# Softmax row sums from a column of ones in the value products

### What does this kernel compute?

```
scores = einsum('bhqd,bhkd->bhqk', q, k) * attn_scale
scores = where(causal, scores, -inf)
probs = softmax(scores, axis=-1)          # exp(scores - max) / row sum
out = einsum('bhqk,bhkd->bhqd', probs, v) # v = nkv @ w_dv, nkv: 64 latent values per key
```

### What does the change do?

The latent values get a 65th column: 1.0 beside the high part and 0.0 beside the low part, set once by GpSimd. The product of the probabilities with them is then 65 columns wide for each part (130 for the high probabilities, 65 for the low ones), and its last column is the row sum. The exponentials no longer accumulate; the reciprocal reads the row sum from the summed output, and stands behind the output sum of the same head.

```diff
--- before.py
+++ after.py
@@ -1137,8 +1137,9 @@
         ms_eps = sb("ms_eps", [P, TPB, 2])
         rrms = sb("rrms", [P, TPB, 2])
         lat = sb("lat", [P, 2, 3 * P])
-        v16 = sb("v16", [P, TPB, 2 * RKV], F16)
-        o_raw = sb("o_raw", [P, 2, NOWN, RKV])
+        VW = RKV + 1
+        v16 = sb("v16", [P, TPB, 2, VW], F16)
+        o_raw = sb("o_raw", [P, 2, NOWN, VW])
 
 
         kq = sb("kq", [P, 2 * S + 4 * QN], F32R)
@@ -1151,7 +1152,6 @@
         q_raw = sb("q_raw", [P, 2, QN])
         half_min = sb("half_min", [P, 2])
         neg_max = sb("neg_max", [P, 2, NOWN])
-        row_sum = sb("row_sum", [P, 2, NOWN])
         r_sum = sb("r_sum", [P, 2, NOWN])
         FIRST = TPB
         BLOCKS = TPB + HALF
@@ -1176,7 +1176,7 @@
         q_done, q_copied, q_hi_done, q_lo_done = (sem(n) for n in ("q_done", "q_copied", "q_hi_done", "q_lo_done"))
 
         s_done, max_done, exp_done = ([sem(f"{n}{i}_done") for i in range(NOWN)] for n in ("s", "max", "exp"))
-        half_min_done = sem("half_min_done")
+        half_min_done, ones_done = sem("half_min_done"), sem("ones_done")
         pt_done, p_hi_done, p_lo_done = sem("pt_done"), sem("p_hi_done"), sem("p_lo_done")
         pv_done, r_sum_done, o_summed, o_kept = (sem(n) for n in ("pv_done", "r_sum_done", "o_summed", "o_kept"))
         ot_done, ot_hi_done, ot_lo_done, y_done, x_added = (sem(n) for n in (
@@ -1237,8 +1237,8 @@
 
             def split_values(i):
                 pool.wait_ge(lat_done, LATS * (i + 1))
-                nc.gpsimd.tensor_tensor(v16[:, order[i], RKV:2 * RKV], lat[:, i % 2, 2 * P:2 * P + RKV],
-                                        v16[:, order[i], 0:RKV], ALU.subtract).then_inc(v_lo_done, 1)
+                nc.gpsimd.tensor_tensor(v16[:, order[i], 1, 0:RKV], lat[:, i % 2, 2 * P:2 * P + RKV],
+                                        v16[:, order[i], 0, 0:RKV], ALU.subtract).then_inc(v_lo_done, 1)
 
             def head_lo(h):
                 pool.wait_ge(mh_hi_done, h + 1)
@@ -1264,10 +1264,12 @@
 
                 pool.wait_ge(o_summed, h + 1)
                 pool.wait_ge(r_sum_done, h + 1)
-                nc.gpsimd.tensor_tensor(o[:, :, h * RKV:(h + 1) * RKV], o_raw[:, h % 2, :, :],
+                nc.gpsimd.tensor_tensor(o[:, :, h * RKV:(h + 1) * RKV], o_raw[:, h % 2, :, 0:RKV],
                                         r_sum[:, h % 2, :].unsqueeze(2).to_broadcast([P, NOWN, RKV]), ALU.mult
                                         ).then_inc(o_kept, 1)
 
+            for n, counts in enumerate((1.0, 0.0)):
+                nc.gpsimd.memset(v16[:, :, n, RKV:VW], counts).then_inc(ones_done, 1)
             inverse_deviation(L, pool, norm, [OWN[1]], 1, 1)
             for i in range(TPB):
                 rms(i)
@@ -1309,7 +1311,7 @@
                     scaled(dst[:, 0:RQ], 0, RQ, 0, nq_scaled)
                 scaled(dst[:, 2 * P:2 * P + RKV], RQ, RKV, 1, lat_done)
                 nc.vector.tensor_copy(dst[:, 2 * P + RKV:3 * P], src[:, RQ + RKV:PROJ]).then_inc(lat_done, 1)
-                scaled(v16[:, t, 0:RKV], RQ, RKV, 1, lat_done)
+                scaled(v16[:, t, 0, 0:RKV], RQ, RKV, 1, lat_done)
 
             def latents_lo(i):
                 t, src = order[i], turned_b[i % 2]
@@ -1356,18 +1358,15 @@
                                         p_hi[:, h % 2, blocks, :], ALU.subtract).then_inc(p_lo_done, 1)
 
             def invert_sums(h):
-                for e in exp_done:
-                    dve.wait_ge(e, h + 1)
-                if h >= 2:
-                    dve.wait_ge(o_kept, h - 1)
-                nc.vector.reciprocal(r_sum[:, h % 2, :], row_sum[:, h % 2, :]).then_inc(r_sum_done, 1)
+                dve.wait_ge(o_summed, h + 1)
+                nc.vector.reciprocal(r_sum[:, h % 2, :], o_raw[:, h % 2, :, RKV]).then_inc(r_sum_done, 1)
 
             def sum_output(h):
                 dve.wait_ge(pv_done, NOWN * (h + 1))
                 if h >= 2:
                     dve.wait_ge(o_kept, h - 1)
-                nc.vector.tensor_reduce(o_raw[:, h % 2, :, :], o_b[:, 0:NOWN * 2 * RKV].rearrange(
-                    "p (t s n) -> p t n s", t=NOWN, n=RKV), AX_X, ALU.add).then_inc(o_summed, 1)
+                nc.vector.tensor_reduce(o_raw[:, h % 2, :, :], o_b[:, 0:NOWN * 2 * VW].rearrange(
+                    "p (t s n) -> p t n s", t=NOWN, n=VW), AX_X, ALU.add).then_inc(o_summed, 1)
 
             for tiles in ([OWN[1]], rest):
                 for t in tiles:
@@ -1403,17 +1402,17 @@
                 probs_lo(h - 1, 0)
                 if h >= 2:
                     sum_output(h - 2)
+                    invert_sums(h - 2)
                 whole_half(h)
                 masked_half(h, 1)
                 probs_lo(h - 1, 1)
                 masked_half(h, 0)
                 probs_lo(h - 1, 2)
-                invert_sums(h - 1)
             for g in range(GROUPS):
                 probs_lo(H - 1, g)
-            invert_sums(H - 1)
             for n in range(NOWN):
                 sum_output(H - NOWN + n)
+                invert_sums(H - NOWN + n)
                 dve.wait_ge(ot_hi_done, n + 1)
                 nc.vector.tensor_tensor(ot_lo[:, n, 0:KO - 1, :], turned_early(n), ot_hi[:, n, 0:KO - 1, :], ALU.subtract
                                         ).then_inc(ot_lo_done, 1)
@@ -1493,8 +1492,7 @@
                 src = s_b[i]
                 at = slice(first_block[i] * P, (first_block[i] + len(groups_of[i]) * PER) * P)
                 nc.scalar.activation(probs[:, h % 2, at].rearrange("p (a w) -> p a w", w=BANK), src, ACT.Exp,
-                                     scale=-1.0, bias=neg_max[:, h % 2, i:i + 1], accum_out=row_sum[:, h % 2, i:i + 1]
-                                     ).then_inc(exp_done[i], 1)
+                                     scale=-1.0, bias=neg_max[:, h % 2, i:i + 1]).then_inc(exp_done[i], 1)
 
             def probs_hi(h, i):
                 for g in groups_of[i]:
@@ -1633,14 +1631,16 @@
                     pe.wait_ge(o_summed, h)
                 else:
                     pe.wait_ge(absorbed.c_lo_done, absorbed.NG)
-                dst = o_b[:, i * 2 * RKV:(i + 1) * 2 * RKV]
+                    pe.wait_ge(ones_done, 2)
+                dst = o_b[:, i * 2 * VW:(i + 1) * 2 * VW]
                 last = len(groups_of[i]) * PER - 1
                 for k in range(last + 1):
                     if k % PER == 0:
                         pe.wait_ge(p_lo_done, group(h, groups_of[i][k // PER]) + 1)
 
-                    for n, (pr, w) in enumerate(((p_hi, 2 * RKV), (p_lo, RKV))):
-                        mm = nc.tensor.matmul(dst[:, 0:w], pr[:, h % 2, first_block[i] + k, :], v16[:, k, 0:w],
+                    for n, (pr, w) in enumerate(((p_hi, 2), (p_lo, 1))):
+                        mm = nc.tensor.matmul(dst[:, 0:w * VW], pr[:, h % 2, first_block[i] + k, :],
+                                              v16[:, k, 0:w, :].rearrange("p s n -> p (s n)"),
                                               start=(k == 0 and n == 0), stop=(k == last and n == 1))
                 mm.then_inc(pv_done, 1)
```

### What does the profiler show before the change?

How to read it: one execution, slowest core, us unless ns; L and a number is a source line. 1 busy time by engine, 2 the same in 40 slices (tenths; PEclk the granted TensorE clock), 3 DMA queues, 4 the chain that set the end, 5 groups by cost and what they waited for, 6 DMA issues and landing times.

```text
span 244.5 us, 4774 instructions; the slowest of 8 cores (240.5 to 244.5 us)
## 1 busy us (share of the span) xinstructions
PE 226.8 (93%) x1715; PEld 198.4 (81%) x1715; DVE 168.1 (69%) x424; ACT 132.5 (54%) x285; POOL 86.9 (36%) x156
## 2 busy tenths in 40 slices
PE   6789992888999999999999899999999999999995
PEld 5569881777788888796886789988899988789794
DVE  3555378697667356658698688788888788885453
ACT  2445570354643323244564777776777776783252
POOL 4317596064010002601657354445554443201100
PEclk9799997799999999999999999999999999999999
DMA  6976683000797000000000000000000000000001
GB/s 148 235 212 169 150 193 68 0 1 3 218 222 249 0 3 0 1 0 4 0 0 3 1 3 0 3 1 0 3 3 0 4 1 0 4 3 0 0 3 43
DMA packets 23095, 11.92 MB, mean 49 GB/s; under 512 B 12704, under 2 KB 23072, under 8 KB 23072
## 3 DMA queue, kind: packets, MB, share of 16 engines
q1 hardware_dynamic: 23072, 11.62, 18.6%
HBM read 11.36 MB, written 0.26 MB: 48 GB/s over the span
## 4 chain that ended last, share of the span: by engine, by line
PE 16%; DVE 15%; issue 13%; ACT 8%; DVEq 0%; POOLq 0%; POOL 0%
DVE pair L1347 5%; ACT b_probs L1495 4%; DVE b_half_min L1338 4%; ACT b_p_hi L1505 3%; DVE b_o_raw L1369 2%; PE one L1700 2%; PE pair L1569 2%; PE pair L1091 2%; PE one L757 2%; PE one L1100 2%; DVE b_p_lo L1355 2%; PE one L1091 1%; PE pair L770 1%; PE pair L1616 1%; PE pair L1558 1%
## 5 line engine op out<-in xcount | busy, mean ns | idle before, releaser
L1616 PE MATMUL pair<-b_kq 128*128 128x512 f32 x144 | 41.3, 411 | 0.0
L1355 DVE TENSOR_TENSOR b_p_lo<-one,b_p_hi 128x512 f16<-128x512 f32 x48 | 33.0, 690 | 11.9 <-ACT b_p_hi L1505 11.8
L1505 ACT ACTIVATE b_p_hi<-one 128x512 f16<-128x512 f32 x48 | 26.9, 595 | 18.7 <-PE one L1627 18.7
L1495 ACT ACTIVATE b_probs<-pair,b_neg_max 128x512 f32<-128x512 f32 (+1 forms) x32 | 28.9, 902 | 0.5 <-DVE b_neg_max L1347 0.4
L1627 PE MATMUL one<-ident,b_probs 128*128 128x128 f32 x192 | 27.1, 277 | 1.0 <-ACT b_probs L1495 1.0
L1616 PEld LDWEIGHTS pair<-b_kq 128*128 128x128 f32 x144 | 24.7, 189 | 3.4
L165 POOL TENSOR_TENSOR ln_var_eps<-ln_mv,eps 128x1 f32<-128x1 f32 (+3 forms) x13 | 2.6, 199 | 62.8 <-DVE ln_mv L158 62.7
L1627 PEld LDWEIGHTS one<-ident,b_probs 128*128 128x128 f32 x192 | 21.6, 140 | 4.0 <-ACT b_probs L1495 1.5
L1643 PE MATMUL one<-b_v,b_p_hi 128*128 128x128 f16 x192 | 20.9, 221 | 0.5 <-DVE b_o_raw L1369 0.3
L1643 PE MATMUL one<-b_v,b_p_lo 128*128 128x64 f16 x192 | 19.9, 193 | 0.0
L1258 POOL CAST b_kq<-b_q_raw 128x256 fp32r<-128x256 f32 x14 | 5.6, 397 | 37.5 <-ACT b_q_raw L1486 37.5
(11 more groups left out here) (236 smaller groups left out, 632.7 us busy)
## 6 DMA issues: line engine op xcount, KB each, us to landing
wide<-in_w_proj SPq DMA_DIRECT2D x1, 2048.0 KB, 15.5
wide<-in_w_dq_nope_t SPq DMA_DIRECT2D x1, 1536.0 KB, 9.1
x_res<-in_x SPq DMA_DIRECT2D x3, 256.0 KB, 7.4
wide<-in_gate_t SPq DMA_DIRECT2D x2, 320.0 KB, 6.9
wide<-in_up_t SPq DMA_DIRECT2D x2, 320.0 KB, 4.5
wide<-in_down_t SPq DMA_DIRECT2D x1, 640.0 KB, 5.6
w_dk<-in_w_dk_nope_t SPq DMA_DIRECT2D x1, 512.0 KB, 8.7
w_dv<-in_w_dv_t SPq DMA_DIRECT2D x1, 512.0 KB, 9.8
```

The source lines that it names most:

```text
L1355: nc.vector.tensor_tensor(p_lo[:, h % 2, blocks, :], pt_b[g].rearrange("p (k n) -> p k n", n=P), p_hi[:, h % 2, blocks, :], ALU.subtract). ...
L1495: nc.scalar.activation(probs[:, h % 2, at].rearrange("p (a w) -> p a w", w=BANK), src, ACT.Exp, scale=-1.0, bias=neg_max[:, h % 2, i:i + 1 ...
L1505: nc.scalar.activation(p_hi[:, h % 2, blocks, :], pt_b[g].rearrange("p (k n) -> p k n", n=P), ACT.Copy).then_inc(p_hi_done, 1)
L1616: mm = nc.tensor.matmul(s_b[i][:, a, :], q[:, h % 2, own], keys[:, a * CH:(a + 1) * CH], start=(n == 0), stop=(n == len(terms) - 1))
```

### What were the times without the change?

| | |
|---|---|
| time, median of 3 runs | 245.11 us (245.04 to 246.5) |
| span of the profiled execution (slowest core) | 244.5 us |
| cores' spans, granted TensorE clock | 240.5 to 244.5 us, 0.979 to 0.993 |
| busy over the span | TensorE 93%, VectorE 69%, ScalarE 54%, GpSimd 36% |
| busy in 150 to 170 us (20.00 us) | TensorE 20.00, its weight loads 18.08, VectorE 16.26, ScalarE 15.59, GpSimd 9.84 |
| one head of the loop (output sum at 159.67, at 164.87) | 5.20 us |
| accumulator reads after the exponentials (L1495) | 32, mean 193 ns |
| reciprocals (L1363) | 16, mean 157 ns |

### What was predicted before the run?

The prediction took a loop over ScalarE and VectorE, 5.20 us a head, as the bound, with TensorE packed too. +0.27 - 0.14 = +0.13 us a head, over 14 heads +1.8 us: 246.9 us, range 244.9 to 249.2.

### Faster or slower?

The kernel needs nearly the same time, 0.44% more.

The changed kernel takes 246.56 us (median of 12 runs) against 245.35 us for the kernel before on the same chips (12 runs); the ratio is 1.0044, 95% interval 1.0022 to 1.0065, which is 0.5 to 1.6 us slower. One of the 12 runs after (266.59 us) shows a granted clock of 0.82 to 0.89 on four cores, and the ratio leaves such slow runs out. The profiled executions do not show the loss in their spans (244.4 us after, 244.5 before), as the first output sum comes 1.2 us earlier in the one after (142.87 against 144.08); it shows in the length of a head.

What follows compares the result with a forecast made beforehand.

Steps and rivals of the forecast that it cites:

- +0.27 us for the reciprocal: VectorE, between output sum and half minimum: sum 0.41, wait 0.03 to 0.14, reciprocal 0.10 to 0.16, replacing 0.34 us.
- -0.14 us for the accumulator read: ScalarE, second read, just before the copies: on the loop; without it copies start about 0.14 us earlier, limited by transposes.
- The read that was called free: ScalarE, first accumulator read, 0.19 us: removing it gains nothing, since the second exponential waits for VectorE's minimum.
- TensorE with hardly any slack: TensorE in the head loop: claimed to be packed too, beside the ScalarE-VectorE loop of 5.20 us a head.
- 15 ns a head: TensorE, value products: three columns added to each of 12 pairs, estimated from 85 ns for 192 columns.
- slow streaming of such widths: Slow-side rival, TensorE: products with 65 or 130 columns on odd-length rows stream more slowly; no size or separate chance given.

### Why was the prediction right?

It forecast +1.8 us (246.9 us, range 244.9 to 249.2), from +0.27 us for the reciprocal and -0.14 us for the accumulator read, 0.13 us a head. Measured: 246.56 us, 0.5 to 1.6 us above the kernel before, 0.10 us a head. The loss by the reciprocal's place was right in kind. Both terms were too large, by 0.07 and 0.04 to 0.05 us in opposite directions, and the gain was booked to the wrong one of the two reads, so that the balance is in part luck.

- **The main cause.** The change puts the reciprocal of the row sums between the output sum and the half minimum on VectorE, inside the loop of masked minimum, first exponential, transposes, copy, low part, output sum and half minimum that sets the 5.20 us of a head. With that move alone, everything else as before, a head took 5.39 us and the kernel 1.0083 of before. With the whole change but the reciprocal moved back into VectorE's idle time, a head took 5.16 us and the kernel 0.9964. So the loss is the reciprocal's place, not the column of ones.
- **The size of the reciprocal's term.** Forecast were 0.27 us of 0.20 to 0.33 (its own parts add up to 0.37 at the top: 0.41 + 0.14 + 0.16 - 0.34); measured were 0.20. The wait behind the output sum was 0.04 us (sum 164.07 to 164.49, reciprocal 164.53), the low end of what was allowed, and the half minimum follows the reciprocal's start by 0.08 us, where 0.10 to 0.16 were taken. Of the 0.20 us, 0.12 are waiting: without a dependence the next instruction starts 0.34 us after the sum, with one 0.46 us.
- **The wait between two VectorE instructions.** The Trainium skill, "VectorE: DVE Perf Modes", section "The DRAIN you can't avoid", says of eight copies in a row on VectorE that a semaphore after each costs nothing extra. The trace shows 0.12 us here for an instruction that needs the result of the one just ahead, against one that does not, so the measurement decides. The Trainium skill adds in the same section that a next instruction that is not held starts earlier. The trace of the kernel before agrees: the half minimum starts 0.07 us before the end of the sum ahead of it (165.21 against 164.87 + 0.41).
- **The read that was called free was the one on the loop.** The first of the two reads a head was said to be hidden, because the second exponential waits for VectorE's minimum. That holds for the exponential (it starts 0.04 us after the minimum's read has ended, and 0.03 us in the kernel before, where ScalarE's own read ended at the same time, 162.89), but TensorE's first transposes wait for the first exponential too, and for its read: they start 0.05 us after the end of the read in the kernel before (162.89, 162.94) and 0.05 us after the end of the exponential in the changed one (162.09, 162.14), 1.25 and 1.16 us after its start. That is 0.09 of the 0.10 us that the loop won.
- **The read that was called worth 0.14 us.** The second read was said to hold the copies. They start 0.31 us after the start of the fourth transpose with the reads (163.64 before) as without them (162.84 after), and 0.70 us after the first transpose in both, so the transposes held them already in the kernel before. In the changed kernel ScalarE itself could have started them sooner: the instruction behind the second exponential started 0.59 us after it in the kernel before (162.89, 163.48), the copies 0.65 us after it here. The transposes were named as the limit only for the time behind the change. No run leaves out one read alone, so that what the second would cost once the transposes stand earlier stays open.
- **TensorE with hardly any slack.** That was right (in the kernel before, the first transpose on TensorE followed the last value product after 0.08 us, 0.05 us more than without a wait), and it bears on what the change could have brought. With the reads left out and nothing put in their place a head took 5.14 us and the kernel 0.9954 of before, with the column of ones and a hidden reciprocal 5.16 us, both with no gap before the transposes. Of the 0.10 us only 0.04 to 0.06 can be had before TensorE's own time takes over.
- **The wider products.** Of the three more columns in each of 12 pairs of value products, 15 ns a head were forecast and, as a rival, slow streaming of such widths. With the wide products alone a head took 5.207 us and the kernel 0.9991 of before (0.9969 to 1.0014); where TensorE is packed the width costs 24 ns. That is 9 ns more than in proportion to the columns and no slow streaming.

The Trainium skill, "Perfetto Trace Analysis", section "Tensor Engine Instruction (MATMUL, LD_WEIGHTS)", says that TensorE's end times are a model, not a measurement. This case agrees: the chain that ended last in the changed kernel shows TensorE alone through the loop, without a gap, while the starts show one: the first transpose follows the last product after 0.14 us, where 0.03 us are usual, so that TensorE waits 0.11 us a head for the exponential.

### What carries over to other kernels?

When work is taken off one engine, look where the work that replaces it is put: an instruction in an engine's idle time costs nothing, the same instruction between two links of the loop costs its start and the wait for its input, and here that (0.20 us) was twice what the work taken off gave back (0.10 us). To find what an instruction waits for, compare kernels: the releaser is the one from which the distance stays the same (0.31 us here from the fourth transpose to the copies), and not simply the neighbour on the same engine. A dependent pair on VectorE was cheapest here with an independent instruction between the two, and 0.14 us of waiting in the chain is room for a small one. Where several engines are within 1% or 2% of the pace, the gain of any one of them ends at the next: compare distances of starts, not busy shares, to see how near it is.

### What did the runs show of the hardware?

- An accumulator read of ScalarE has a record of 0.19 us and begins 0.10 us before the exponential's record ends. An instruction on another engine that waits for the exponential waits for the read too: TensorE's first transpose starts 0.05 us after the end of the read, and without a read 0.05 us after the end of the exponential, which is 0.09 us sooner.
- On VectorE a dependence on the instruction just ahead turned a distance of 0.34 us into 0.46 us. One instruction further on, behind the half minimum, the same dependence cost nothing.
- Float16 products with 130 and 65 columns in rows of 260 bytes keep the durations of those with 128 and 64 (221 and 192 ns against 221 and 193) and their distance grows by about 2 ns a pair.
